# The relative-value band of P computed a second time in row layout, with weight rounding on GpSimd and the far terms three head pairs ahead

### What does this kernel compute?

```python
pos = jnp.arange(S)                                   # S = 2048, H = 16, dk = 64, MAX_REL = 32
rel_idx = jnp.clip(pos[None, :] - pos[:, None], -MAX_REL, MAX_REL) + MAX_REL
rel_k, rel_v = rel_k_emb[rel_idx], rel_v_emb[rel_idx]
scores = jnp.einsum('bihd,bjhd->bhij', Q, K) * inv_sqrt_dk
scores = scores + jnp.einsum('bihd,ijd->bhij', Q, rel_k) * inv_sqrt_dk
attn = jax.nn.softmax(scores, axis=-1)
ctx = jnp.einsum('bhij,bjhd->bihd', attn, V) + jnp.einsum('bhij,ijd->bihd', attn, rel_v)
...
def weight_quant(w):
    scale = 1.0 / jnp.clip(jnp.mean(jnp.abs(w)), 1e-05)
    return jnp.clip(jnp.round(w * scale), -1, 1) / scale
```

### Which lines change?

The band of P is no longer transposed by DMA. TensorE computes the band's scores again with queries as rows (`pe_e`: for each of four query tiles and two heads, a product of 192 columns and one that adds `cbuf`), and ScalarE exponentiates them straight into `pw` (`act_e`). `sp_near`, `sp_edge` and the waits of `act_exp` go. Rounding goes from ScalarE to GpSimd (three steps there), the sums of magnitudes in attention from ScalarE to VectorE. `pe_f` runs three pairs ahead at items 9 to 12 instead of two ahead at 2 to 5; within an item TensorE's order is now scores, first pass, then the small products.

```diff
--- before.py
+++ after.py
@@ -187,9 +187,9 @@
     def _counts(self):
 
         k = 0
-        self.k_f, self.k_m, self.k_s, self.k_w = {}, {}, {}, None
+        self.k_f, self.k_m, self.k_s, self.k_e, self.k_w = {}, {}, {}, {}, None
         self.m_slots = {}
-        for m in range(2):
+        for m in range(3):
             for q in range(4):
                 self.k_f[m, q] = k
                 k += 1
@@ -198,8 +198,14 @@
         k += 1
         for g in range(NG):
             n, i = g // 16, g % 16
+            for hp in range(2):
+                self.k_s[g, hp] = k
+                k += 1
             if self.f_at(g):
-                self.k_f[n + 2, i - 2] = k
+                self.k_f[n + 3, i - 9] = k
+                k += 1
+            if self.e_at(g):
+                self.k_e[n, i - 2] = k
                 k += 1
             if self.m_at(g):
                 self.k_m[n + 1] = k
@@ -208,22 +214,12 @@
             if self.w_at(g):
                 self.k_w = k
                 k += 1
-            for hp in range(2):
-                self.k_s[g, hp] = k
-                k += 1
-        a, b = 0, 0
-        self.n_wta, self.n_wtb = [], []
-        for n in range(NP):
-            for i, u in enumerate(self.near(n // 8)):
-                c = 2 * len(self.bands(n // 8, u))
-                a, b = (a + c, b) if i < 3 else (a, b + c)
-            if n // 8 in (0, 3):
-                a += 2
-            self.n_wta.append(a)
-            self.n_wtb.append(b)
 
     def f_at(self, g):
-        return g // 16 + 2 < NP and 2 <= g % 16 < 6
+        return g // 16 + 3 < NP and 9 <= g % 16 < 13
+
+    def e_at(self, g):
+        return 2 <= g % 16 < 6
 
     def m_at(self, g):
         return g // 16 + 1 < NP and g % 16 == 13
@@ -609,6 +605,22 @@
                          self.ident[:, c:128], start=False, stop=(t == near[-1]))
         x.then_inc(s["p2"], 1)
 
+    def pe_e(self, e, n, t):
+
+        s, k = self.sem, self.k_e[n, t]
+        tt = 4 * (n // 8) + t
+        w0, w1 = self.window(tt)
+        k0 = 128 * tt - 32
+        self.p2_free(e, k)
+        for hp in range(2):
+            o = self.p2(k)[:, hp * WIN + w0:hp * WIN + w1]
+            q, kb = self.qmt(n, hp) + t * 128, self.kbt(n, hp)
+            cb = n % 2 * CBW + 96 + (hp * 4 + t) * CB
+            e.matmul(o, self.qm[:, q:q + 128], self.kb[:, kb + k0 + w0:kb + k0 + w1],
+                     start=(hp == 0), stop=False)
+            x = e.matmul(o, self.ident[:, :], self.cbuf[:, cb + w0:cb + w1], start=False, stop=(hp == 1))
+        x.then_inc(s["p2"], 1)
+
     def pe_av(self, e, a):
 
         s, n, i = self.sem, a // 16, a % 16
@@ -656,16 +668,18 @@
             self.pe_p1(e, g)
         for g in range(NG + 3):
             if g < NG:
+                self.pe_s2(e, g, 0)
+                self.pe_s2(e, g, 1)
+                if g + LEAD < NG:
+                    self.pe_p1(e, g + LEAD)
                 if self.f_at(g):
-                    self.pe_f(e, g // 16 + 2, g % 16 - 2)
+                    self.pe_f(e, g // 16 + 3, g % 16 - 9)
+                if self.e_at(g):
+                    self.pe_e(e, g // 16, g % 16 - 2)
                 if self.m_at(g):
                     self.pe_m(e, g // 16 + 1)
                 if self.w_at(g):
                     self.pe_wsum(e)
-                self.pe_s2(e, g, 0)
-                self.pe_s2(e, g, 1)
-                if g + LEAD < NG:
-                    self.pe_p1(e, g + LEAD)
             for a in self.av_items(g):
                 self.pe_av(e, a)
             if g >= 16 and g % 16 == 2:
@@ -697,12 +711,21 @@
         s, k, x = self.sem, self.k_s[g, hp], 2 * g + hp
         if x >= NPT:
             e.wait_ge(s["av"], x - NPT + 1)
-        if hp == 0 and g % 16 == 8:
-            e.wait_ge(s["wta"], 16 * self.n_wta[g // 16])
-        if hp == 0 and g % 16 == 11:
-            e.wait_ge(s["wtb"], 16 * self.n_wtb[g // 16])
         e.wait_ge(s["p2"], k + 1)
         e.activation(self.pt[:, x % NPT * 512:x % NPT * 512 + 512], self.p2(k), AF.Exp).then_inc(s["p2_act"], 1)
+
+    def act_e(self, e, n, t):
+
+        s, k = self.sem, self.k_e[n, t]
+        w0, w1 = self.window(4 * (n // 8) + t)
+        if t == 0:
+            e.wait_ge(s["pw_z"], 1 if n < 24 else 2)
+        if t == 0 and n >= 2:
+            e.wait_ge(s["u_out"], 32 * (n - 1))
+        e.wait_ge(s["p2"], k + 1)
+        e.activation(bass.AP(self.pw, (n % 2 * 8 + t) * WIN + w0, [[16 * WIN, 128], [4 * WIN, 2], [1, w1 - w0]]),
+                     self.p2(k)[:, 0:2 * WIN].rearrange("p (h c) -> p h c", h=2)[:, :, w0:w1],
+                     AF.Exp).then_inc(s["p2_act"], 1)
 
     def act_norm(self, e, n, hp):
         s = self.sem
@@ -720,44 +743,30 @@
         w = self.wst[:, i % 2 * 1024: i % 2 * 1024 + 1024]
         e.activation(w, w, AF.Abs, accum_out=self.wsum[:, i:i + 1]).then_inc(s["w_abs"], 1)
 
-    def act_round(self, e, i):
-        s = self.sem
-        w = self.wst[:, i % 2 * 1024: i % 2 * 1024 + 1024]
-        c = 2 + i // 32
-        e.wait_ge(s["w_in%d" % (i % 2)], 16 * (32 + i // 2 + 1))
-        e.wait_ge(s["w_sc"], 5)
-        e.activation(w, w, AF.Identity, bias=self.rndc[:, 0:1],
-                     scale=self.sw[:, c:c + 1]).then_inc(s["w_rnd"], 1)
-
     def act_attention(self, e):
         s = self.sem
-        for m in range(2):
+        for m in range(3):
             for q in range(4):
                 self.act_f(e, m, q)
         self.act_m(e, 0)
-        w = ABS_PROJ
         for g in range(NG):
             n, i = g // 16, g % 16
+            self.act_exp(e, g, 0)
+            if i == 3 and n:
+                self.act_norm(e, n - 1, 0)
+            self.act_exp(e, g, 1)
+            if i == 3 and n:
+                self.act_norm(e, n - 1, 1)
             if self.f_at(g):
-                self.act_f(e, n + 2, i - 2)
+                self.act_f(e, n + 3, i - 9)
+            if self.e_at(g):
+                self.act_e(e, n, i - 2)
             if self.m_at(g):
                 self.act_m(e, n + 1)
             if self.w_at(g):
                 e.wait_ge(s["p2"], self.k_w + 1)
                 e.activation(self.sw[:, 0:2], self.p2(self.k_w)[:, 0:2], AF.Copy,
                              scale=1.0 / (D * DH)).then_inc(s["p2_act"], 1)
-            self.act_exp(e, g, 0)
-            if i == 3 and n:
-                self.act_norm(e, n - 1, 0)
-            self.act_exp(e, g, 1)
-            if i == 3 and n:
-                self.act_norm(e, n - 1, 1)
-            if i % 4 == 1 and w < 64 and n >= 1:
-                self.act_abs(e, w)
-                w += 1
-            if i % 4 == 0 and self.tern_at(n, i // 4):
-                self.act_round(e, 3 * (n - W_PB - 1) + i // 4)
-        assert w == 64
         for hp in range(2):
             self.act_norm(e, NP - 1, hp)
 
@@ -800,6 +809,12 @@
         q0 = (n % 8) * S + (n // 8) * 512
         e.tensor_mul(self.qt[d, q0:q0 + 512], self.av(hp)[d, :], self.rc[d, :]).then_inc(s["nrm"], 1)
 
+    def dve_abs(self, e, i):
+        s = self.sem
+        e.wait_ge(s["w_in%d" % (i % 2)], 16 * (i // 2 + 1))
+        e.tensor_reduce(self.wsum[:, i:i + 1], self.wst[:, i % 2 * 1024: i % 2 * 1024 + 1024],
+                        axis=AX, op=ALU.add, apply_absolute_value=True).then_inc(s["w_abs"], 1)
+
     def dve_attention(self, e):
         s = self.sem
         for g in range(16):
@@ -808,9 +823,10 @@
         self.dve_mrow(e, 0)
         for g in range(16, LEAD):
             self.dve_max(e, g)
+        w = ABS_PROJ
         for g in range(NG):
             n, i = g // 16, g % 16
-            if self.m_at(g):
+            if i == 14 and n + 1 < NP:
                 self.dve_mrow(e, n + 1)
             if g + LEAD < NG:
                 self.dve_max(e, g + LEAD)
@@ -819,6 +835,9 @@
             if i == 4 and n:
                 self.dve_normalise(e, n - 1, 0)
                 self.dve_normalise(e, n - 1, 1)
+            if i % 4 == 2 and w < 64 and n >= 1:
+                self.dve_abs(e, w)
+                w += 1
             if g == 16 * W_PB + 6:
                 e.wait_ge(s["w_abs"], 64)
                 e.reduce_sum(self.sw[:, 6:8], self.wsum[:, :].rearrange("p (a c) -> p a c", c=32),
@@ -844,19 +863,26 @@
         for m in range(2):
             self.gp_rel_out(e, m)
             self.gp_rel_back(e, m)
+        self.gp_rel_out(e, 2)
+        for m in range(2):
+            e.wait_ge(s["q_out%d" % m], 128 * 2)
+        e.memset(self.pw[:, :], 0.0).then_inc(s["pw_z"], 1)
         i = 0
         for n in range(NP):
+            if n == 24:
+                e.wait_ge(s["u_out"], 32 * n)
+                e.memset(self.pw[:, :], 0.0).then_inc(s["pw_z"], 1)
             if self.tern_at(n, 0):
                 self.gp_ternary(e, i)
                 i += 1
-            if n + 2 < NP:
-                self.gp_rel_out(e, n + 2)
             if n + 2 < NP:
                 self.gp_rel_back(e, n + 2)
             for j in range(1, 3):
                 if self.tern_at(n, j):
```

(57 more changed lines are left out.)

### Where does the old version spend its time?

One profiled execution on the slowest core, in us unless ns is written; L12 is line 12 of the kernel. 1 busy time (PEld: TensorE's weight loads), 2 busy tenths in 40 slices (PEclk: granted clock), 3 DMA queues, 4 the chain that ended last, 5 costly groups with the idle time before them and its releaser, 6 DMA issues.

```text
span 3030.3 us, 31710 instructions; the slowest of 8 cores (2985.5 to 3030.3 us)
## 1 busy us (share of the span) xinstructions
PE 1796.8 (59%) x8450; PEld 791.7 (26%) x8450; DVE 1431.0 (47%) x1696; ACT 1034.5 (34%) x1709; POOL 328.8 (11%) x367
## 2 busy tenths in 40 slices
PE   3793545444566546556465465565664668786866
PEld 1341212122222222222222222222222223333332
DVE  5242523322344434334344344344286777777882
ACT  0123234333444445345354454454300322222310
POOL 2000100000001212212122112121121000000000
PEclk9896677777778777777787787777876979898987
DMA  9579343333345454454454544543644001020203
GB/s 163 133 213 242 80 93 85 87 80 86 81 104 112 108 107 102 105 112 99 112 113 96 116 102 108 113 95 79 156 142 143 1 14 29 14 98 14 91 24 116
DMA packets 337234, 300.64 MB, mean 99 GB/s; under 512 B 242025, under 2 KB 287082, under 8 KB 336554
## 3 DMA queue, kind: packets, MB, share of 16 engines
q1 hardware_dynamic: 306986, 252.47, 33.2%
q0 software_dynamic: 30080, 46.15, 8.0%
HBM read 200.59 MB, written 76.09 MB: 91 GB/s over the span
## 4 chain that ended last, share of the span: by engine, by line
SPq 37%; PE 24%; DVE 15%; DMA 11%; issue 10%; ACT 3%; DVEq 0%; ACTq 0%; POOL 0%; POOLq 0%
SPq L964 27%; DMA wst<-w_in 8%; PE pss L1184 5%; PE pss L603 4%; PE pss L1201 4%; PE pss L583 3%; DVE mxc L769 2%; DVE acc L1325 2%; PE pss L434 2%; SPq L302 2%; DVE h L1303 1%; PE psc L1201 1%; ACT pt L705 1%; PE psc L626 1%; PE psm L626 1%
## 5 line engine op out<-in xcount | busy, mean ns | idle before, releaser
L769 DVE TENSOR_REDUCE mxc<-pss 128x1 f32<-128x1024 f32 x512 | 625.9, 1225 | 1110.2 <-PE pss L583 811.9
L603 PE MATMUL pss<-qm,kb 128*128 128x512 bf16 x1024 | 407.6, 435 | 798.8 <-ACT pt L705 550.0
L705 ACT ACTIVATE pt<-pss 128x512 bf16<-128x512 f32 x1024 | 570.5, 594 | 338.9 <-PE pss L603 217.5
L583 PE MATMUL pss<-kb,qm 128*128 128x512 bf16 x1024 | 376.6, 441 | 19.2 <-DMA cbuf<-f_d 14.9
L603 PEld LDWEIGHTS pss<-qm,kb 128*128 128x128 bf16 x1024 | 106.5, 105 | 1001.7 <-issue 977.1
L1184 PE MATMUL pss<-xqt,w1q 128*128 128x512 bf16 x1024 | 260.6, 413 | 104.6 <-DVE h L1303 104.6
L1251 ACT ACTIVATE h<-pss,cb,cw 128x512 f32<-128x512 f32 x128 | 98.7, 777 | 420.5 <-PE pss L1184 362.7
L1201 PE MATMUL pss<-w2s,xq 128*128 128x512 fp8e4 x768 | 218.6, 395 | 25.5 <-DVE y L1373 13.0
L626 PE MATMUL psc<-pt,vb 128*128 128x512 bf16 (+3 forms) x696 | 222.9, 369 | 0.6 <-ACT pt L705 0.5
L626 PE MATMUL psm<-pt,vb 128*128 128x512 bf16 (+3 forms) x696 | 220.7, 365 | 1.9 <-DVE qt L801 1.6
L729 ACT ACTIVATE wst<-wst,rndc,sw 128x1024 f32<-128x1024 f32 x64 | 79.1, 1236 | 372.8 <-DMA wst<-w_in 372.8
(11 more groups left out here) (154 smaller groups left out, 1956.5 us busy)
## 6 DMA issues: line engine op xcount, KB each, us to landing
wst<-w_in SPq DMA_DIRECT2D x128, 512.0 KB, 5.2
kb<-k_d SPq DMA_DIRECT2D x64, 256.0 KB, 3.9
w2s<-w2q_d SPq DMA_DIRECT2D x32, 512.0 KB, 3.6
f_d<-fbuf POOLq DMA_DIRECT2D x64, 192.0 KB, 2.8
cbuf<-f_d POOLq DMA_DIRECT2D x64, 192.0 KB, 3.7
u_d<-pw SPq DMA_DIRECT2D x64, 192.0 KB, 5.9
pw<-pt SPq DMA_TRANSPOSE x736, 2.4
xr<-x_in SPq DMA_DIRECT2D x16, 512.0 KB, 3.9
```

The source lines that it names most:

```text
L583: x = e.matmul(o[:, h * 512:h * 512 + 512], self.qm[:, q:q + 128], self.kb[:, self.kbt(m, hp) + c0:self.kbt(m, hp) + c0 + 512], start=True ...
L603: x = e.matmul(o, self.kb[:, kt:kt + 128], self.qm[:, q:q + 512], start=True, stop=not near)
L705: e.activation(self.pt[:, x % NPT * 512:x % NPT * 512 + 512], self.p2(k), AF.Exp).then_inc(s["p2_act"], 1)
L769: e.reduce_max(self.mxc[:, c:c + 1], self.pss[g % 2][:, :], axis=AX).then_inc(s["mx"], 1)
```

### What were the times without the change?

| | |
|---|---|
| time, median of 3 | 3047.49 us (3044.06 to 3056.86) |
| profiled execution | 3031.86 us; span of its slowest core 3030.3 us (cores 2985.5 to 3030.3) |
| TensorE matmul busy | 1796.8 us, 59% |
| VectorE busy | 1431.0 us, 47% |
| ScalarE busy | 1034.5 us, 34% |
| GpSimd busy | 328.8 us, 11% |
| chain that ended last, largest parts | SyncE queue line 964 27%; load of `wst` 8%; TensorE line 1184 5% |
| mean granted TensorE clock, slowest core | 0.795 |

### What was expected?

SyncE's queue of transposing transfers was taken to bound attention. Per pair 55.5 - 25 + 2.2 = 32.7 us, plus 1.8, gave 34.5; 32 x (57 - 34.5) = 720 us saved, so 2,330 us, between 2,230 and 2,470.

### Did it help?

Change in run time: -21.9%.

The changed kernel takes 2,386.06 us (median of four, 2,369.41 to 2,413.09); its ratio to the kernel before is 0.7815, 95% interval 0.7759 to 0.7872, 661 us less. The prediction was 2,330 us with a range of 2,230 to 2,470. In some executions one die runs at a lower granted clock and takes longer: all ratios leave these out, and rows of the kernel with the second band computation alone come from core 3, on the undisturbed die. Gains in us further down are differences of ratios times 3,047 us.

What follows compares the result with a forecast made beforehand.

Steps and rivals of the forecast that it cites:

- Main cause: Attention: SyncE's queue of 736 transposing transfers, 1.19 us each, 27 us per pair, sets the length; removing them saves 720 us.
- The wait: Attention: exponentials of items 8 and 11 wait for the transposing transfers, and TensorE with them, 25 of 55.5 us per pair.
- The sum: Attention, 32 pairs: 32 x (57 - 34.5) = 720 us saved; the other stages stay as they are.
- The 57: Attention before the change: 32 pairs take about 1,808 us, 57 us each.
- the 34.5: Attention after the change: estimated us per pair, from 55.5 - 25 + 2.2 = 32.7, plus 1.8.
- 25 us of TensorE's idle time: Attention, per pair of 55.5 us: score products idle, mostly behind ScalarE's exponentials; the change removes all of it.
- 2.2 us of products: TensorE, per pair: 16 added products of 192 columns, 0.27 us each by their row, about 2.2 us pipelined.
- 1.8 us for denser transfers: Attention, per pair: 1.8 us added for denser DMA traffic, 27 us of transfers that must fit into 34.
- The rounding: ScalarE, per pair: three roundings of 1.24 us move to GpSimd, taking 3.7 us from ScalarE's 26.2.
- The alternative cause: Rival in the experiments: ScalarE's in-order wait for weight loads, 106.1 us in 300, set the pair; no chance given.
- The new limit: Attention after the change: TensorE with its two-bank exchange with ScalarE limits, 32.7 us per pair before denser DMA traffic.
- The DMA load: Attention: a DMA share of 0.49 of 55.5 us is 27 us of transfers per pair, to fit into 34.

### Why was the prediction right, and where its terms were off?

**Main cause.** The prediction said that SyncE's queue of transposing transfers bounds attention, and that their removal is the gain. That held. The second computation of the band, put alone into the kernel before, took it to 0.852 of its time (450 us less); the complete change with the transposes put back stood at 0.947, so that their removal is worth some 503 us of the 661 in its place. 736 transfers of 1.19 us each in one in-order queue held up whatever stood behind them or waited for them. The replacement is cheap: 128 activations of 0.49 us, and products that keep TensorE busy 4.0 us per pair.

**The wait** was named wrongly. The prediction said that the exponentials of two items per pair wait for the transposes, and TensorE with them. The trace of the kernel before has such waits only 12 times in all (us in total, times):

```profile
who waited for it (us, times):
  ACT pt L705: 65.3, 12
```

Between 1,400 and 1,700 us there is none. What stood there was ScalarE before a rounding, 106.1 us in 300, for a load of weights that SyncE issues right behind the last transposes of a pair. The chain of the kernel before shows the order (start, length, what):

```profile
1452.82 1.14 SPq L964
1454.06 5.23 DMA wst<-w_in
1459.75 0.82 issue
1460.57 0.58 ACT pt L705
```

The load starts when the last transpose has been issued, and the exponentials behind the rounding start when it has landed. With the rounding taken off ScalarE and the transposes left in place, the exponentials waited for the transposes themselves, 101.0 us in 300, and the kernel won only 162 us. The queue set the length of a pair by either way, so that the removal won what was forecast though the wait that it ended was mostly the other one: over the whole execution ScalarE stood 372.8 us before roundings for loads, against the 65.3.

The Trainium skill, page "VectorE: DVE Perf Modes", section "The three transpose paths", gives 1,309 ns for a 128x128 transpose by DMA against 390 ns on TensorE; its section "Rules for kernel authors" prefers TensorE where a result in PSUM will do. The trace's 1.19 us on SyncE's queue, for blocks of 32 or 128 rows by 128, is near the first number; from issue to landing they took 2.4 us (median). This kernel computes the block again and does not transpose it on TensorE, so the second number was not seen here.

**The sum.** Predicted was a fall from 57 to 34.5 us per pair, 720 us in all; measured were 661. The 57 is a mean over all pairs, the 34.5 was built on a late stretch and taken for all of them. The later 22 intervals took exactly 34.5 us (54.8 before), but the first eight took 42.1 (65.2 before), as four weight loads per pair are taken there for the sums of magnitudes. Those 8 x (42.1 - 34.5) = 61 us are the 56 us between 2,330 and 2,386. Their cause was shown: VectorE waits in its order for a load that SyncE issues only after it has waited for the band's write to land and has issued the reads of `ut`. With just this load put ahead, the first intervals fell to 36.1 us and the kernel by 42 us.

That the later pairs met 34.5 us is partly luck: its terms missed, and their errors cancelled. The prediction took all of 25 us of TensorE's idle time away and added 2.2 us of products and 1.8 us for denser transfers. From the windows, TensorE's idle time fell from 23.7 us in a pair of 55.5 (171.81 busy in 300) to 5.4 in a pair of 35.0, 18.3 us; its busy time did not rise by 2.2 but fell from 31.8 to 29.6, though the band's products were busy 4.0 us, not 2.2. The other products became shorter (a score product 393 ns for 431) while the mean granted clock rose from 0.78 to 0.95. The 2.2 us does not follow from the row that it cites either: 42 products of 192 columns were busy 7.9 us there, which is 3.0 us for 16. No run isolates the 1.8 us.

**The rounding** was counted as 3.7 us of ScalarE's busy time per pair, on an engine that was not the limit. Put back on ScalarE it cost 7.8 us per pair, 167 us in all, of which 113.7 are waits for loads: ScalarE stood 7.78 us before one rounding, with the exponentials of the next items behind it, as the load was queued behind the band's write. The rest was not split further. The 25 us of TensorE's idle time per pair that the prediction took away in one piece held this wait too; both kept the same engine standing, so that neither could be read from the idle time of before alone. The alternative cause, work on the weights in ScalarE's order, was thus real, but second: the parts of the change other than the band won 162 us in the presence of the transposes, 215 without them (0.8521 - 0.7815 of 3,047).

The Trainium skill, page "TensorE: Matmul & The Clock Gate", section "Architectural detail: the array is 16× 32×32, not 1× 128×128", says that the queues of ScalarE and VectorE are strictly first in, first out. The traces agree: with the rounding back on ScalarE, exponentials whose score products had started by 1,127.82 us began only at 1,136.90, behind the 7.78 us wait.

**The far terms** had no term in the sum. With them two pairs ahead again, and the small products ahead of the scores (these were not run apart), the kernel took 119 us more; the first pass then waited 38.6 us in 300 for the skewed terms, against 3.1.

**The new limit** was named as TensorE with its exchange of two banks. This is only partly borne out. The later pairs have TensorE busy 84% of the time, at a mean granted clock of 0.94, and its score products still stand 41.6 us in 300 behind ScalarE and VectorE. The clock did rise with the density. Two windows of the kernel before (busy us of TensorE first, the granted clock third from the end) and one pair of the changed kernel:

```profile
1454.00:1461.00 7.00, 0.00 (x0) 0.00 (x0) 0.00 (x0) 1.58 (x2) 0.16 (x1) 0.50 0.82 156
...
1468.00:1475.00 7.00, 5.62 (x32) 2.75 (x33) 5.44 (x5) 4.33 (x9) 0.00 (x0) 1.00 0.42 107
```

```profile
1000.00:1035.00 35.00, 29.62 (x178) 14.54 (x177) 22.23 (x23) 24.60 (x46) 12.86 (x16) 0.95 0.77 150
```

While TensorE stood empty the clock was at its lower level, in the dense window at its upper one, and a pair of the changed kernel has 0.95. The DMA load was well read: 27 us of engine time per pair, which is now a share of 0.77 of some 35. No run isolates what sets the 34.5 us. The chain of the changed kernel over 1,000 to 1,300 us has the two passes of score products first, and the skewed read of the far terms, whose landing the prediction did not price, at 11.2%:

```profile
by line: PE pss L579 16.7%; PE pss L599 16.7%; issue 13.2%; DMA cbuf<-f_d 11.2%; PE psc L638 6.9%; PE psm L638 6.9%; DVE mxc L778 3.5%; ACT lnt L736 3.3%; ACT pw L726 3.0%; PE pss L604 2.6%; PE pss L619 2.5%; PE pss L621 2.1%; DVE qm L803 2
```

### What carries over to other kernels?

An in-order queue or engine that waits for a late transfer makes everything behind it late: move the waiting step to an engine on which nobody waits (rounding on GpSimd, 7.8 us per pair), or issue the load ahead of the wait (two lines exchanged, 42 us). Count issues on a DMA queue like instructions of an engine: 23 small transfers of 1.19 us cost 27 us per pair though they moved little (from 1,482 to 1,489 us of the kernel before, when SyncE issued nothing else, the mean DMA share was 0.07). Follow a wait to what issued the late transfer, and to what stood ahead of it in its queue: here the wait for a load was the work of the transposes. When an idle time is to be removed, split it by stretches in which different side work runs, and price each wait that may inherit it.

### What did the runs show of the hardware?

While the transfers came closer together, they landed later: the write of the far terms took 5.9 us from issue to landing (median) for 2.8 before, their skewed read 7.0 for 3.7, at a DMA share of 0.76 for 0.49 in the late stretches. Whether a lead that just sufficed by the old landing times would have failed by this alone was not tried. With the rounding back on ScalarE, one weight load issued right behind the band's write was awaited until 11.4 us after the issue, with a median of 5.6 over 300 us of that kernel.

The same 1,024-column sums cost 1.22 us on VectorE; on ScalarE they cost 1.06 us, and some 1.13 with the read of the accumulated sum that follows. Yet the kernel with them on ScalarE was 76 us slower: the time of the operation itself did not decide.
